# A pre-norm decoder layer: cross attention's output projection in three fp32r products, and the order of banks and turns in self-attention

## The chip, the cores and the metric

The kernel runs on one core of a Trainium2 chip. Its time is the device time of one execution in microseconds (us), lower is better. Five engines work side by side and wait for each other through semaphores: TensorE (PE; its weight loads are shown apart as PEld), VectorE (DVE), ScalarE (ACT), GpSimd (POOL) and SyncE (SP), which here only issues DMAs.

## The reference

Three sublayers on x of 32 x 64 x 512 float32, 2048 tokens in all, each with a residual and a layer norm in front:

```python
x = x + attn(_layernorm(x), Wq, bq, Wk, bk, Wv, bv, Wo, bo)        # 32 heads of 16, causal, over 64 positions
x = x + xattn(_layernorm(x), ctx_4096, Wq, bq, Wk, bk, Wv, bv, Wo, bo)
x = x + ffn(_layernorm(x), gate_w, up_w, down_w, fc1_w, fc2_w, expert_w, ln_gamma, ln_beta)
```

Cross attention works on (channels, positions) = (64, 512) of each batch item: its four projections are 64 x 64, each position attends to the 16 positions around it, in 8 heads of 8 channels, and the output goes through the 64 x 64 matrix Wo:

```python
dots = jnp.einsum('bhdt,bhdtw->bhtw', qh, k_win) * scale
attn = jax.nn.softmax(dots, axis=-1)
out = jnp.einsum('bhtw,bhdtw->bhdt', attn, v_win).reshape(B, C, T)
return _pointwise(Wo, bo, out)
```

## The kernel before

A tile is 128 tokens; there are 16. The program has three stages: self-attention (`attention_phase`, prefix `a_`), cross attention (`window_phase`, prefix `b_`) and the feed-forward part (`expert_phase`, prefix `c_`). The first two lie in one block, in which each engine has one queue written out by hand. The third is a block of its own, which no engine enters before all have finished the first.

**fp32r.** A product is either one fp32 product, or it is split: each operand is written as a high part in the type fp32r (an ACT copy rounds it) and a rest, also fp32r (the operand minus the high part, on DVE or POOL), and `split3` adds high x high, high x low and low x high into one PSUM bank. All large products are split before the change. Cross attention's output projection is one fp32 product.

**Banks.** PSUM has eight banks. Four hold scores. The other four are shared by the named units of a stage: `BANK` says which bank a unit has, and the order of its keys is the order in which the units use it. `work.wait_free` lets a writer wait until the unit before it on the same bank has been read, `wait_full` lets a reader wait for the writer, `wait_read` waits for the reader.

**Self-attention** handles two tiles (a "duo") at a time, d = 0 to 7, in two halves p = 0 and 1. Half 0 of a duo has on PE: scores, the output projection of the half before, V0 (values), then the K projections of the next duo (K0 to K2, 12 products each), the transposes of the probabilities (P00 to P03), K3, and `attend` (O0). ACT copies each K unit out twice (`k_out`, L330), takes the exponentials (L341) and copies each transposed unit out (`probT_out`, L348); DVE adds the bias to the values (`values_out`, L447), which frees V0's bank; POOL multiplies by the reciprocal sums (L287). Ahead of the first duo stands a prologue: the transposes of x (L566), K0 to K3 and Q0 to Q3 of duo 0, the transposes of duo 1.

**Cross attention** handles one tile a slot, i = 0 to 15, the slots 4 to 14 in a loop on most engines. PE's slot i is: `attend(i-1, 0)`, `scores(i, 0)`, transposes, `key(i+1)`, values, `attend(i-1, 1)`, `scores(i, 1)`, `turn_back(i-1)` (four transposes into unit Z, L1265), transposes, `query(i+1)`, values, `project(i-1)` (unit Y, L1271). `scores` (L1220) reads `kmask`, the keys laid out for masked heads. POOL writes it in `spread_keys` (L923, two instructions), into a single buffer, so that `spread_keys(i+1)` waits until `scores(i, 1)` has read it. PE waits for it ahead of the last product of `attend(i, 0)` (`before_scores`), with five further waits behind or beside it:

```python
def before_scores(m, p):
    if p == 0:
        work.wait_read(pe, "Q", m)
        wait(pe, kmask_ready, m + 1)
    for r in range(4):
        wait(pe, score_freed[r], 2 * m + p)
```

After the last slot PE has `turn_back(15)`, `project(15)` and the last two products of the expert weights (L1384), whose results ACT copies twice (L1391, L1393) and POOL subtracts (L1397); that is the last work of the block.

Of the kernel before, what the change touches and what calls it, by code (L numbers as in the profile page):

```python
# [8 lines left out]
P = 128  # L9
# [123 lines left out]
def attention_phase(nc, ctx, sems, psum, consts, x, wqT, bq, wkT, bk, wvT, bv, woT, bo, y, out, spare):  # L133
# [5 lines left out]
    def sem(name):  # L139
# [39 lines left out]

    BANK = {"Y1": 0, "V0": 1, "K0": 2, "K1": 3, "K2": 0, "P00": 3, "P01": 2, "P02": 0, "P03": 3, "K3": 1, "O0": 2,  # L180
            "Q0": 0, "Y0": 3, "V1": 1, "Q1": 2, "Q2": 0, "P10": 2, "P11": 3, "P12": 0, "P13": 2, "Q3": 1, "O1": 3,
# [68 lines left out]
    def gpsimd(pool, window):  # L250

        pool.memset(vbd[:], 0.0).then_inc(zeros_ready, 1)
        pool.memset(ident[:], 0.0).then_inc(const_step, 1)
# [40 lines left out]
        pool.wait_ge(pow_ready, 2)  # L294
        rstd_of(0)
        rstd_of(1)
        split_low("o")
# [18 lines left out]
    def scalar(act, window):  # L316
# [62 lines left out]
        for d in range(DUOS):  # L379
            more = d < DUOS - 1  # L380
            if not more:
                window.k_out(0)
                window.q_out(0)
            for r in range(3):
                exp(d, 0, r)
            if more:
                k_out(d + 1, 0)
            exp(d, 0, 3)
            if more:
                for c in range(1, 3):  # L390
                    k_out(d + 1, c)
            for r in range(4):
                probT_out(d, 0, r)
# [166 lines left out]
    def tensor(pe, window):  # L560
# [87 lines left out]

        pe.wait_ge(const_step, 11)
        for p in range(2):  # L650
            x_transposes(0, p)
        for name, halves in (("K", 1), ("Q", 3)):
            for c in range(4):
                transposed(0, name, c, halves)
# [3 lines left out]
        for d in range(DUOS):  # L658
# [11 lines left out]
            if more:  # L670
                for c in range(3):
                    transposed(d + 1, "K", c)
            for r in range(4):
                prob_transposes(d, 0, r)
# [28 lines left out]
def window_phase(nc, ctx, psum, consts, x, cond, w_four, b_four, bv, w_spare, attention, x_stored, y, out, early):  # L703
# [50 lines left out]
    o_rows = sb("o_rows", [P, 4, P])  # L754
    oT = sb("oT", [P, DIM])
    yo, y_stored = out.rows[:, 0, :], out.stored[0]

# [19 lines left out]
    w_lo, chi_ready, clo_ready = sem("w_lo"), sem("chi_ready"), sem("clo_ready")  # L777
    xhi_ready, xlo_ready = sem("xhi_ready"), sem("xlo_ready")
    kmask_ready = sem("kmask_ready")
    score_full = [sem(f"score_full{r}") for r in range(4)]  # L780
# [65 lines left out]
    def gpsimd(pool):  # L846
# [60 lines left out]
        def cond_low(m):  # L907
            wait(pool, chi_ready, m - 1)
            pool.tensor_tensor(c_hl[1][:], cin[:], c_hl[0][:].bitcast(F32), ALU.subtract).then_inc(clo_ready, 1)

        def rows_low(m):
            wait(pool, xhi_ready, m)
            pool.tensor_tensor(x_hl[1][:], xln[:], x_hl[0][:].bitcast(F32), ALU.subtract).then_inc(xlo_ready, 1)
# [14 lines left out]
        def slot(i):  # L928
            if isinstance(i, int) and i == 0:
                weights_low()  # L930
            elif real(i + 1):
                cond_low(i + 1)
            if real(i + 1):
                rows_low(i + 1)
            if real(i + 2):
                add_norm(i + 2)
            if real(i + 1):
                spread_keys(i + 1)
            if isinstance(i, int) and i in EXPERT_SLOTS:
                early.up_low(pool, EXPERT_SLOTS.index(i))  # L940
# [4 lines left out]
        def rest():  # L945
            steps(pool, slot, LAST - 2, LAST, first_full=5)
            for c in range(KC):
                early.lat_low(pool, c)
# [3 lines left out]
    def scalar(act):  # L952
# [49 lines left out]
        def oT_out(m):  # L1002
            work.wait_full(act, "Z", m)
            act.activation(oT[:], work.tile("Z")[:], ACT.Copy).then_inc(work.freed_sem("Z"), 1)

# [134 lines left out]
    def tensor(pe):  # L1140
# [127 lines left out]
        def project(m):  # L1268
            work.wait_read(pe, "Z", m)
            work.wait_free(pe, "Y", m)  # L1270
            pe.matmul(work.tile("Y")[:], w_two["o"], oT[:], start=True, stop=True).then_inc(work.full_sem("Y"), 1)  # L1271

# [600 lines left out]
```

## Time and profile before

| | |
|---|---|
| median of 3 runs | 812.06 us (811.54 to 814.03) |
| profiled execution, its own time | 815.7 us |
| its span, first to last instruction | 814.0 us |
| PE / PEld busy | 94% / 80% |
| DVE / ACT / POOL busy | 64% / 54% / 43% |
| mean granted TensorE clock | 0.983 |

The span is divided into self-attention (0 to about 302 us), cross attention (to about 554) and the feed-forward part (to 814). Busy is the share of time in which an engine has an instruction running; matmuls overlap, so that one of 280 ns may follow the other by 120 ns. Starts of matmuls, not their durations, tell how fast PE goes.

### The profile page before, as it was taken

How to read it: one execution, taken by the hardware profiler on the slowest of the kernel's cores; microseconds unless marked ns; L12 is line 12 of the kernel's file. 1: busy time of each engine (PE TensorE's matmuls, PEld its weight loads, DVE VectorE, ACT ScalarE, POOL GpSimd, SP SyncE). 2: the span in 40 equal slices, each digit the busy share in tenths (PEclk: the TensorE clock that was granted, in tenths of full speed). 3: DMA queues.
4: the chain of work that ended last, by engine and by line, in shares of the span. 5: the costliest groups of instructions: out<-in, count | busy, mean ns of one | idle time of the engine just before them, and what ended most of it. 6: DMA issues, size and time to landing. Idle time of an engine off the chain costs nothing. (4 is left out here: it accounts for less than half of the span.)

```text
span 814.0 us, 30685 instructions
## 1 busy us (share of the span) xinstructions
PE 763.0 (94%) x12967; PEld 651.2 (80%) x12967; DVE 521.1 (64%) x1104; ACT 437.3 (54%) x918; POOL 351.8 (43%) x399
## 2 busy tenths in 40 slices
PE   5899999999999888999999999996999999999996
PEld 5788787888888666888788887765898898898894
DVE  5768777787877786787777887634654355355342
ACT  5645443554545438999889888853432332332330
POOL 3423333442344344456444454313563463463452
PEclk9999999999999999999999999997999999999999
DMA  7110102022111102361322324205020120120110
GB/s 276 61 54 28 53 27 79 2 79 84 66 46 35 41 28 81 93 217 65 116 77 88 105 64 143 79 32 192 25 79 26 52 77 26 52 77 0 52 53 26
DMA packets 31598, 58.13 MB, mean 71 GB/s; under 512 B 3888, under 2 KB 4272, under 8 KB 31536
## 3 DMA queue, kind: packets, MB, share of 16 engines
q1 hardware_dynamic: 31536, 57.25, 21.1%
q8 instruction: 46, 0.75, 0.4%
q14 instruction: 16, 0.13, 0.0%
HBM read 44.65 MB, written 12.58 MB: 70 GB/s over the span
## 5 line engine op out<-in xcount | busy, mean ns | idle before, releaser
L287 POOL TENSOR_TENSOR a_stage<-a_stage,a_rs 128x512 f32<-128x512 f32 x64 | 65.6, 1043 | 111.2 <-DVE a_rs L467 111.0
L1566 ACT ACTIVATE c_relu<-bank 128x256 f32<-128x256 f32 x64 | 24.3, 380 | 101.0 <-PE bank L119 101.0
L1072 DVE TENSOR_REDUCE b_mx<-bank 128x8 f32<-128x384 f32 x128 | 67.5, 548 | 12.3 <-PE bank L1220 12.2
L119 PE MATMUL bank<-c_xT_hi,e_up_hi 128*128 128x256 f32 x256 | 72.3, 283 | 1.5 <-DVE c_xT_lo L1621 1.5
L119 PE MATMUL bank<-c_xT_lo,e_up_hi 128*128 128x256 f32 x256 | 72.2, 282 | 0.0
L119 PE MATMUL bank<-c_xT_hi,e_up_lo 128*128 128x256 f32 x256 | 72.1, 282 | 0.0
L999 ACT ACTIVATE b_probT<-bank 128x512 f32<-128x512 f32 x128 | 66.2, 607 | 9.0 <-PE bank L1233 8.9
L923 POOL TENSOR_TENSOR b_kmask<-b_k_flat,b_place_of 128x1024 f32<-128x1024 f32 x32 | 59.9, 1893 | 24.4 <-PE bank L1220 24.4
L341 ACT ACTIVATE a_stage<-a_stage 128x512 f32<-128x512 f32 x64 | 40.3, 630 | 53.4 <-DVE a_stage L459 53.0
L1076 DVE TENSOR_TENSOR b_prob<-bank,b_mx 128x384 f32<-128x384 f32 x128 | 67.2, 545 | 0.0
L1233 PE MATMUL bank<-ident,b_prob 128*128 128x128 f32 x512 | 62.5, 275 | 1.5 <-ACT b_vaug L986 1.5
L1233 PEld LDWEIGHTS bank<-ident,b_prob 128*128 128x128 f32 x512 | 56.0, 140 | 6.9 <-issue 6.5
L1511 POOL TENSOR_TENSOR c_hid_lo<-c_hidden,c_hid_hi 128x256 fp32r<-128x256 f32 x64 | 54.2, 859 | 15.5 <-ACT c_hid_hi L1570 15.2
L1255 PEld LDWEIGHTS bank<-b_vaug,b_probT 128*32 128x32 f32 x4096 | 41.3, 109 | 23.3 <-issue 19.5
L994 ACT ACTIVATE b_prob<-b_prob 128x384 f32<-128x384 f32 x128 | 58.6, 533 | 0.0
L1255 PE MATMUL bank<-b_vaug,b_probT 128*32 128x18 f32 x4096 | 46.7, 186 | 7.0 <-issue 6.1
L119 PEld LDWEIGHTS bank<-c_xT_hi,e_up_hi 128*128 128x128 f32 x256 | 48.9, 191 | 2.2 <-issue 1.9
L119 PE MATMUL bank<-c_down_hi,c_hid_hi 128*128 128x512 f32 x128 | 50.6, 396 | 0.0
L119 PE MATMUL bank<-c_down_lo,c_hid_hi 128*128 128x512 f32 x128 | 50.6, 395 | 0.0
L119 PE MATMUL bank<-c_down_hi,c_hid_lo 128*128 128x512 f32 x128 | 50.5, 395 | 0.0
L986 ACT ACTIVATE b_vaug<-bank 64x256 f32<-64x256 f32 x128 | 49.1, 384 | 1.1
L330 ACT ACTIVATE a_kT<-bank,a_bk_par,a_par_of 128x256 f32<-128x256 f32 x64 | 32.5, 560 | 31.1 <-PE bank L119 31.1
(217 smaller groups left out, 2179.7 us busy)
## 6 DMA issues: line engine op xcount, KB each, us to landing
a_xin<-in_x SPq DMA_DIRECT2D x8, 512.0 KB, 4.0
a_xres<-in_x SPq DMA_DIRECT2D x16, 256.0 KB, 3.5
after_attention<-a_yo SPq DMA_DIRECT2D x16, 256.0 KB, 2.0
b_xin<-after_attention SPq DMA_DIRECT2D x16, 256.0 KB, 2.8
b_xres<-after_attention SPq DMA_DIRECT2D x16, 256.0 KB, 2.9
b_cin<-in_ctx SPq DMA_DIRECT2D x16, 256.0 KB, 2.5
b_cin_v<-in_ctx SPq DMA_DIRECT2D x16, 256.0 KB, 2.6
after_window<-b_yo SPq DMA_DIRECT2D x16, 256.0 KB, 2.5
```

The lines of the kernel that those rows point to most:

```text
L119: last = pe.matmul(out, lhs(a, c), rhs(b, c), start=start and n == 0, stop=stop and n == len(passes) - 1)
L287: pool.tensor_tensor(prob[:, r], prob[:, r], rs[:, r].unsqueeze(2).to_broadcast([P, GH, SEQ]), ALU.mult).then_inc(prob_ready, 1)
L341: act.activation(prob[:, r], prob[:, r], ACT.Exp).then_inc(exp_done, 1)
L923: ins = pool.tensor_tensor(kmask[:, e:e + 2, PADL:PADL + DIM], k_flat[:].unsqueeze(1).to_broadcast([P, 2, DIM]), place_of[:, e:e + 2].unsq ...
L986: ins = act.activation(vaug[e * KROWS:(e + 1) * KROWS, v * 8 + h * 4:v * 8 + h * 4 + 4, :, e * XHD:(e + 1) * XHD], work.tile(u)[v * KROWS: ...
L994: act.activation(prob[p][:, r, :, 0:KEYS], prob[p][:, r, :, 0:KEYS], ACT.Exp).then_inc(exp_done, 1)
L999: act.activation(probT[:, r], work.tile(u)[:].rearrange("p (g t) -> p g t", t=P), ACT.Copy)\
L1072: dve.tensor_reduce(mx[:, r, :], scores_of(r), AX_X, ALU.max).then_inc(mx_ready, 1)
L1076: dve.tensor_tensor(prob[p][:, r, :, 0:KEYS], scores_of(r), mx[:, r].unsqueeze(2).to_broadcast([P, 2 * HQ, KEYS]), ALU.subtract)\
L1233: ins = pe.transpose(work.tile(u)[:, g * P:(g + 1) * P], prob[p][:, r, 2 * g:2 * g + 2, :], ident[:])
L1255: ins = pe.matmul(work.tile(u)[j * QB:(j + 1) * QB, at:at + VC], probT[:, r, 2 * s + pair, j * QB:(j + 1) * QB], vaug[:, blk, g, :], start ...
L1511: pool.tensor_tensor(hid[1][:, c, :], hidden[:, c % 2, :], hid[0][:, c, :].bitcast(F32), ALU.subtract)\
```

## The change

Four edits. Line numbers of the changed kernel are larger by 9 to 22 from the middle of the first stage on.

1. `project(m)` becomes a `split3` of Wo's parts, which exist already (`b_w_hi`, `b_w_lo`), with two new tiles `b_oT_hi` and `b_oT_lo`. ACT reads unit Z twice, once into `oT` and once into the high part, and frees it after the second copy. POOL subtracts (`out_low`), in slot i for tile i-1, between `add_norm(i + 2)` and `spread_keys(i + 1)`; for the last tile at the end. PE waits for that subtraction in place of the copy.
2. Self-attention's half 0: the units have other banks, P00 is transposed ahead of K2 and not behind it, and ACT's copies follow that order, with all four exponentials ahead of the K copies.
3. PE transposes the identity onto itself, 32 times ahead of the first transposes of x and 10 times behind them, into a score bank that nobody reads then (`turn_identity`). Its wait for `const_step` is divided: 4 for the identity, 11 (all constants) further down.
4. POOL clears `vbd` after the first `rstd_of`, not as its first instruction.

```diff
-    BANK = {"Y1": 0, "V0": 1, "K0": 2, "K1": 3, "K2": 0, "P00": 3, "P01": 2, "P02": 0, "P03": 3, "K3": 1, "O0": 2,
+    BANK = {"Y1": 0, "V0": 1, "K0": 2, "K1": 3, "P00": 2, "K2": 0, "P01": 3, "P02": 2, "P03": 1, "K3": 0, "O0": 3,
             "Q0": 0, "Y0": 3, "V1": 1, "Q1": 2, "Q2": 0, "P10": 2, "P11": 3, "P12": 0, "P13": 2, "Q3": 1, "O1": 3,
...
-        pool.memset(vbd[:], 0.0).then_inc(zeros_ready, 1)
...
         rstd_of(0)
+        pool.memset(vbd[:], 0.0).then_inc(zeros_ready, 1)
         rstd_of(1)
...
-        pe.wait_ge(const_step, 11)
+        def turn_identity(times):
+            for _ in range(times):
+                pe.transpose(score[3][:, 0:P], ident[:], ident[:])
+
+
+        pe.wait_ge(const_step, 4)
+        turn_identity(32)
         for p in range(2):
             x_transposes(0, p)
+        turn_identity(10)
+        pe.wait_ge(const_step, 11)
...
             values(d, 0)
             if more:
-                for c in range(3):
+                for c in range(2):
                     transposed(d + 1, "K", c)
-            for r in range(4):
+            prob_transposes(d, 0, 0)
+            if more:
+                transposed(d + 1, "K", 2)
+            for r in range(1, 4):
                 prob_transposes(d, 0, r)
...
+        def out_low(m):
+            wait(pool, work.freed_sem("Z"), work.before("Z", m) + 1)
+            pool.tensor_tensor(o_hl[1][:], oT[:], o_hl[0][:].bitcast(F32), ALU.subtract).then_inc(olo_ready, 1)
...
             if real(i + 2):
                 add_norm(i + 2)
+            if real(i - 1):
+                out_low(i - 1)
             if real(i + 1):
                 spread_keys(i + 1)
...
             steps(pool, slot, LAST - 2, LAST, first_full=5)
+            out_low(LAST)
...
             work.wait_full(act, "Z", m)
-            act.activation(oT[:], work.tile("Z")[:], ACT.Copy).then_inc(work.freed_sem("Z"), 1)
+            wait(act, olo_ready, m)
+            act.activation(oT[:], work.tile("Z")[:], ACT.Copy)
+            act.activation(o_hl[0][:], work.tile("Z")[:], ACT.Copy).then_inc(work.freed_sem("Z"), 1)
...
         def project(m):
-            work.wait_read(pe, "Z", m)
+            wait(pe, olo_ready, m + 1)
             work.wait_free(pe, "Y", m)
-            pe.matmul(work.tile("Y")[:], w_two["o"], oT[:], start=True, stop=True).then_inc(work.full_sem("Y"), 1)
+            split3(pe, work.tile("Y")[:], split_weights(3), lambda b, k: o_hl[b][:], 1).then_inc(work.full_sem("Y"), 1)
```

On POOL, the loop that holds slots 5 to 13 of cross attention stood before as follows (L38 and L90 are the loop's register arithmetic; L923 is `spread_keys`):

```order
L909 TENSOR_TENSOR b_cin_lo<-b_cin,b_cin_hi 128x512
L38 REGISTER_ALU
L913 TENSOR_TENSOR b_xln_lo<-b_xln,b_xln_hi 128x512
L38 REGISTER_ALU
L899 TENSOR_TENSOR b_veps<-b_mv,b_eps 128x1
L901 TENSOR_TENSOR b_rstd<-b_veps,b_pow_half 128x1
L38 ISA
L38 REGISTER_ALU
L923 TENSOR_TENSOR b_kmask<-b_k_flat,b_place_of 128x2x512 x2
```

In the changed kernel the same loop has the new subtraction (L926) between `add_norm` and `spread_keys` (now L940):

```order
L922 TENSOR_TENSOR b_cin_lo<-b_cin,b_cin_hi 128x512
L38 REGISTER_ALU
L930 TENSOR_TENSOR b_xln_lo<-b_xln,b_xln_hi 128x512
L38 REGISTER_ALU
L912 TENSOR_TENSOR b_veps<-b_mv,b_eps 128x1
L914 TENSOR_TENSOR b_rstd<-b_veps,b_pow_half 128x1
L38 ISA
L926 TENSOR_TENSOR b_oT_lo<-b_oT,b_oT_hi 128x512
L38 ISA
L38 REGISTER_ALU
L940 TENSOR_TENSOR b_kmask<-b_k_flat,b_place_of 128x2x512 x2
```

Both instructions of `spread_keys` now stand behind the subtraction, and with them behind its wait for ACT's second copy.

On ACT, half 0 of a duo of self-attention stood before as follows (L341 the exponentials, L330 two copies for each K unit, L348 a transposed unit's copy, L353 the copy of O0):

```order
L341 ACTIVATE a_stage<-a_stage 128x512 x3
L330 ACTIVATE a_kT<-bank,a_bk_par,a_par_of 128x256 x2
L341 ACTIVATE a_stage<-a_stage 128x512
L330 ACTIVATE a_kT<-bank,a_bk_par,a_par_of 128x256 x4
L348 ACTIVATE a_stage<-bank 128x512 x4
L330 ACTIVATE a_kT<-bank,a_bk_par,a_par_of 128x256 x2
L353 ACTIVATE a_oT_hi<-bank 128x512
```

In the changed kernel it is:

```order
L341 ACTIVATE a_stage<-a_stage 128x512 x4
L330 ACTIVATE a_kT<-bank,a_bk_par,a_par_of 128x256 x4
L348 ACTIVATE a_stage<-bank 128x512
L330 ACTIVATE a_kT<-bank,a_bk_par,a_par_of 128x256 x2
L348 ACTIVATE a_stage<-bank 128x512 x3
L330 ACTIVATE a_kT<-bank,a_bk_par,a_par_of 128x256 x2
L353 ACTIVATE a_oT_hi<-bank 128x512
```

The copy of K2 moved behind that of P00, the fourth exponential ahead of K0's copies.

## Rows read from the trace of the kernel before

**Rows 1.** Busy time by stretch: length, PE, PEld, DVE, ACT, POOL, clock, DMA, GB/s.

```profile
180.00:220.00 40.00, 39.34 (x647) 34.81 (x647) 29.96 (x62) 20.71 (x40) 13.79 (x15) 1.00 0.23 76
460.00:500.00 40.00, 38.97 (x1412) 33.00 (x1412) 30.78 (x69) 35.65 (x80) 18.24 (x17) 1.00 0.31 98
```

**Rows 2.** Timeline of PE, slots 6 and 7: start, length, instruction, count [idle before].

```profile
401.21 1.08 PE L1271 MATMUL bank<-b_oT,b_w 128*128 128x512 f32 x2
402.21 1.26 PE L1255 MATMUL bank<-b_vaug,b_probT 128*32 128x18 f32 x126
403.75 0.21 PE L1255 MATMUL bank<-b_vaug,b_probT 128*32 128x18 f32 x2 [0.28 <-issue]
407.05 0.48 PE L119 MATMUL bank<-b_cin_hi,b_w_hi 128*128 128x512 f32 x1
407.83 0.38 PE L1186 MATMUL bank<-b_w,b_cin_v 128*128 128x128 f32 x2
418.25 0.21 PE L1255 MATMUL bank<-b_vaug,b_probT 128*32 128x18 f32 x2 [0.28 <-issue]
```

**Rows 3.** Timeline of ACT in the same slots.

```profile
412.51 0.60 ACT L1004 ACTIVATE b_oT<-bank 128x512 f32<-128x512 f32 x1 [0.77 <-PE bank L1265]
413.00 2.06 ACT L999 ACTIVATE b_probT<-bank 128x512 f32<-128x512 f32 x4
```

**Rows 4.** Timeline of POOL in the same slots.

```profile
399.35 1.89 POOL L923 TENSOR_TENSOR b_kmask<-b_k_flat,b_place_of 128x1024 f32<-128x1024 f32 x1
404.99 1.27 POOL L909 TENSOR_TENSOR b_cin_lo<-b_cin,b_cin_hi 128x512 fp32r<-128x512 f32 x1 [3.75 <-ACT b_cin_hi L962]
406.22 1.29 POOL L913 TENSOR_TENSOR b_xln_lo<-b_xln,b_xln_hi 128x512 fp32r<-128x512 f32 x1
411.99 3.75 POOL L923 TENSOR_TENSOR b_kmask<-b_k_flat,b_place_of 128x1024 f32<-128x1024 f32 x2 [1.31 <-PE bank L1220]
```

**Rows 5.** Timeline of all engines at the end of the first block.

```profile
545.80 0.60 ACT L1004 ACTIVATE b_oT<-bank 128x512 f32<-128x512 f32 x1 [4.67 <-PE bank L1265]
546.45 1.12 PE L1271 MATMUL bank<-b_oT,b_w 128*128 128x512 f32 x2 [0.69 <-ACT b_oT L1004]
547.41 3.60 PE L1384 MATMUL bank<-e_tail_f,e_fc_f 128*128 128x512 f32 x8
552.38 1.26 POOL L1397 TENSOR_TENSOR e_lat_lo<-e_lat_f,e_lat_hi 128x512 fp32r<-128x512 f32 x1 [0.45 <-ACT e_lat_hi L1393]
```

**Rows 6.** Timeline of self-attention, half 0 of duo 1, and of duo 6.

```profile
71.24 1.03 PE L621 MATMUL bank<-ident,a_stage 128*128 128x128 f32 x8
71.44 1.02 ACT L330 ACTIVATE a_kT<-bank,a_bk_par,a_par_of 128x256 f32<-128x256 f32 x2 [0.42 <-PE bank L119]
72.61 1.11 PE L621 MATMUL bank<-ident,a_stage 128*128 128x128 f32 x8 [0.33 <-ACT a_kT L330]
...
247.71 1.11 PE L621 MATMUL bank<-ident,a_stage 128*128 128x128 f32 x8 [0.33 <-ACT a_kT L330]
```

**Rows 7.** Timeline of the prologue.

```profile
0.81 1.80 POOL L252 MEMSET a_vbd<- 128x2048 f32 x1 [0.29 <-POOLq L1864]
3.17 0.29 POOL L259 TENSOR_SCALAR_AFFINE_SELECT ident<-ident 128x128 f32<-128x128 f32 x1 [0.17 <-issue]
7.99 1.94 PE L566 MATMUL bank<-ident,a_xln 128*128 128x128 f32 x8 [7.99 <-DVE a_xln L431]
11.54 0.55 PE L119 MATMUL bank<-a_xT_hi,a_wk_hi 128*128 128x256 f32 x1 [1.61 <-DVE a_xT_lo L436]
...
14.66 0.28 PE L119 MATMUL bank<-a_xT_hi,a_wk_lo 128*128 128x256 f32 x1
...
16.32 0.19 POOL L276 TENSOR_TENSOR a_veps<-a_mv,a_eps 128x2 f32<-128x2 f32 x1 [9.05 <-DVE a_mv L425]
26.06 1.07 PE L566 MATMUL bank<-ident,a_xln 128*128 128x128 f32 x8 [0.66 <-ACT a_qT L336]
```

**Rows 8.** Timeline of PE around a stall in the scores of duo 2.

```profile
95.60 0.87 PE L610 MATMUL bank<-a_kT,a_qT 32*64 32x128 f32 x35 [1.41 <-issue]
```

More of the change, by code:

```diff
@@ L383, in scalar @@
                 window.q_out(0)
-            for r in range(3):
+            for r in range(4):
                 exp(d, 0, r)
             if more:
-                k_out(d + 1, 0)
-            exp(d, 0, 3)
+                for c in range(2):
+                    k_out(d + 1, c)
+            probT_out(d, 0, 0)
             if more:
-                for c in range(1, 3):
-                    k_out(d + 1, c)
-            for r in range(4):
+                k_out(d + 1, 2)
+            for r in range(1, 4):
                 probT_out(d, 0, r)
@@ L670, in tensor @@
             if more:
-                for c in range(3):
+                for c in range(2):
                     transposed(d + 1, "K", c)
-            for r in range(4):
+            prob_transposes(d, 0, 0)
+            if more:
+                transposed(d + 1, "K", 2)
+            for r in range(1, 4):
                 prob_transposes(d, 0, r)
@@ L755, in window_phase @@
     oT = sb("oT", [P, DIM])
+    o_hl = [ctx.enter_context(nc.sbuf_tensor(f"b_oT_{part}", [P, DIM], F32R, side="right")) for part in ("hi", "lo")]
     yo, y_stored = out.rows[:, 0, :], out.stored[0]
@@ L778, in window_phase @@
     xhi_ready, xlo_ready = sem("xhi_ready"), sem("xlo_ready")
+    olo_ready = sem("olo_ready")
     kmask_ready = sem("kmask_ready")
```

## The prediction

> **What bounds the kernel now.** I read the busy times by stretch first, then the timelines of PE, ACT and POOL over one slot of cross attention, over one duo of self-attention and over the prologue. In self-attention and in cross attention alike PE has work running for 39 of 40 us [rows 1]; in cross attention ACT is close behind (35.7 of 40) and POOL far off (18.2). A steady slot lasts 14.50 us, from PE's product at 403.75 to the same one at 418.25 [rows 2]. The reader is to see that ahead of that product PE stands idle for 0.28 us "on issue": it is the last of `attend`, with the six waits of `before_scores` in front, and all of them have been fulfilled by then: `spread_keys` began its second half at 399.35 and ended at 401.24 [rows 4], 2.2 us ahead of 403.47, where PE runs dry. So PE waits for nobody in a steady slot, but POOL's chain has a slack of 2.2 us only, and that is what the first edit touches.
>
> **Edit 1, PE's side.** Before, the projection takes PE from 401.21 to 402.21, 1.00 us. A split product of the same shape, that of the keys, takes it from 407.05 to 407.83, 0.78 us [rows 2]. That is 0.22 us a tile, 3.5 us over 16 tiles, if PE remains the bound.
>
> **Edit 1, the chain through POOL.** Follow one slot. ACT begins its copy of Z at 412.51; the next ACT copy of that shape begins 0.49 us later and each takes 0.60 [rows 3], so the second copy ends at 413.60. A release needs 0.05 to 0.1 us to be seen (ACT's copy ends at 546.40, PE starts at 546.45 [rows 5]); I take 0.08: POOL's subtraction begins at 413.68. The same subtraction of x, 128x512 into fp32r, begins 1.23 us after the one ahead of it and lasts 1.29 [rows 4]; so `spread_keys`, which now stands behind it, begins at 414.91 and not at 411.99. It takes 3.75 us [rows 4] and ends at 418.66. PE then still has the rest of its six waits ahead of the product. That costs 0.28 us of idle time when nothing is awaited; with the hop I take 0.35, which gives 419.01 in place of 418.25: **+0.76 us a slot**. It closes on itself: that product opens `scores(i, 0)`, and from there to Z in the same slot PE's work is unchanged (403.75 to 412.51, 8.76 us). In short the slot becomes 8.76 + 1.09 + 0.08 + 1.23 + 3.75 + 0.35 = 15.26 us. PE's 0.22 us from the cheaper product then only makes its wait longer, and is worth nothing. The key layout is put behind an `out_low` in slots 1 to 14, so 14 x 0.76 = 10.6 us.
>
> In slots 3 and 14 ACT has a copy of expert weights (128x1024, about 1.1 us) ahead of Z's, and in a steady slot it stands idle for only 0.77 us there [rows 3], so Z's copy comes 0.3 to 0.35 us late. There was slack for that; now it adds to the slot, 0.7 us in all. Slot 4 had a wait of 0.3 us on the same copies, which the longer slot takes up: net +0.4 us. Bounds of the whole term: with 0.05 us for each hop and 0.2 for the waits a slot costs 0.6, with 0.1 and 0.4 and a subtraction of 1.29 it costs 0.9. So 8.4 to 12.6 us, plus 0 to 0.7.
>
> What is queued behind: on PE everything; on POOL nothing urgent (the keys' rest follows 1 us and more later). Does the projection itself wait for POOL? The rest of o is ready at 413.68 + 1.28 = 414.96, `project` stands at 415.7; covered by 0.7 us. ACT's transposed copies start 0.49 us later (413.49); the bank of the queries is then free at 414.1, some 0.15 us after PE wants it; this is inside PE's new idle time and free.
>
> **Edit 1, the end of the block.** In slot 15 ACT works without a pause, so its second copy delays the last transposes by 0.5 us. Then PE waits for the projection of the last tile: before, copy 545.80 to 546.40, PE at 546.45 [rows 5]. Now copies to 546.89, POOL to 548.25, PE at 548.30: 1.85 us later. The last two weight products (from 547.41), ACT's copies and POOL's last subtraction (552.38) stand behind it, and the block ends with that subtraction. PE gives 0.2 us back through the cheaper product. Together 0.5 + 1.85 - 0.2 = +2.2 us, on the path that everything waits for. Bounds 1.5 to 2.7.
>
> **Edit 2, steady duos.** Before, P00 and P01 go from 71.24, and P02 should follow after 0.87 us (at the pace of 72.61 on, eight transposes in 0.87 us); it starts at 72.61, 1.37 us on: 0.50 us lost, released by ACT's K2 copy, which cannot begin before 71.44 because PE has only then finished K2, and P02 has K2's bank [rows 6]. After: K2's bank is taken next by K3, after three units of transposes (1.3 us after K2's end), and the copy takes 1.0 to 1.1: it just fits. P02 follows P00 on its bank with all of K2 between. P03 follows V0, freed by DVE at about 72.3 against a wish of 72.6; with the fourth exponential earlier DVE no longer waits for it. Each further change between transposes and products costs PE about 0.08 us. So I gain 0.42 us in each of the duos 1 to 6 (six such waits, the last at 247.71 [rows 6]): -2.5 us. Bounds 0 (another bank is now just late) and -3.0. In duo 0 POOL sets the pace of the transposes, in duo 7 too: 0 and +0.1.
>
> **Edits 2 to 4, the prologue.** Before, the K products begin at 11.54 and run at the lower clock level until about 14.6: the product at 11.54 takes 0.55 us, that at 14.66 is the first to take 0.28, as all later ones do [rows 7]. The level rose after PE had worked without a pause since 11.54. After, the identity, now ready at 3.46, is ready 1.7 us earlier, because `vbd`'s fill no longer holds POOL from 0.81 to 2.55 [rows 7]: at 1.8 us. Eight transposes take 1.94 us at the lower level and 1.07 at the upper [rows 7], about 0.22 and 0.11 each, so 32 turns end at 9.0 if the level never rises, at 7 to 8.5 if it rises as it did for the products; x is ready at 7.99. Then K0 could begin at about 11 and run at 2.4 GHz: 3 us of half speed give 1.5 us back. Against it stands the new table of banks, because K2, K3 and Q0 share bank 0: K3 must wait for K2's copies and Q0 for K3's (each a copy pair of 1.02 us and two hops, less what K3 had anyway), some 1.3 us twice, where only Q0 had followed K2; and the old waits for ACT's query copies (0.66 us ahead of 26.06 [rows 7], as much once before) go away, most of them. Step by step I get K0 full at 12.9, K2 at 15.8, its copies to 16.8, K3 to 18.4, copies to 19.5, Q0 to 21.0, Q3 to 25.4, transposes of duo 1 at 26.1: as before (26.06). I take **0**, bounds -0.7 and +3.5 (below). The fill of `vbd` (1.80 us) in its new place lies in the 9.05 us that POOL idles ahead of 16.32 [rows 7] and costs nothing; without that cover it would be 1.8 us on the second norm.
>
> Weighed against a rule: the row on which the saving hangs shows products raising the level, not transposes [rows 7]; transposes at the lower level are seen, a rise after transposes alone is not. If the turns raise nothing, the x transposes begin at 9.0 and end at 10.9, ten more turns end at 13.1, and K0 starts then, at the lower level, up to 3.3 us behind at the end of the prologue. The Trainium skill, page "TensorE: Matmul & The Clock Gate", section "Part 4: PE-mode transpose", says that the full clock does not engage for transposes, since they don't count as work in the same way; by that rule this would be the outcome.
>
> **Sum.** 0 (prologue) - 2.5 + 0.1 + 10.6 + 0.4 + 2.2 = +10.8 us. Against the profiled execution of 815.7 us (span 814.0) that is 826.5; that execution is 3.6 us above the median of 812.06, so on the median 822.9, and I say **823**.
>
> **Not in the sum.** PE stands still "on issue" for 1.41 us in the middle of the scores of duo 2, at 95.60 [rows 8], with nothing awaited, and I count seven such places of 0.5 to 2 us in the first two stages, two of them followed by a low clock. They sit at spots of the instruction stream; 42 more transposes with their weight loads move these spots. They may fall better or worse: 3 us either way.
>
> **Rivals.**
> *The chain through POOL hides.* If the delay of `spread_keys` (2.92 us) stays under its slack of 2.2 plus what is hidden of the waits, PE remains the bound and gains 3.5 us (less the last tile's). It decides at a subtraction or a second copy 0.8 us cheaper than its row. Then 812.06 - 2.5 - 3.3 + 2.2 = 808.5, faster. For it: ACT and POOL are far from full on average. Against it: every link has a row. 5 in 100.
> *The turns don't raise the clock.* The forecast plus 3.3: 826. For it: no rise after transposes alone is in the trace. 15 in 100.
> *The bank order is just late.* K2's copies or V0's reader come after PE in half 0, the 2.5 us don't appear: 825.5. 12 in 100, in part with the one before.
> *Part of the delay hides*, and the whole comes out near no change, 810 to 814: 3 in 100.
>
> **How the numbers follow.** The forecast as written has 65 in 100, with its own range 819 to 827 (chain term -2.2 to +2, the moving stalls 3). The rivals on the slow side reach to 829. Low end 817: the chain at its lower bound and the stalls in my favour. About 2 in 10 are left out beyond 817 to 829. A measurement of this kernel can tell about 0.3% (2.4 us) from no change; faster 0.05, same 0.03, slower 0.92.
>
> **What would show it.** In the changed profile: slots of 15.2 to 15.3 us; PE idle some 0.8 to 1.0 us ahead of the last product of `attend`; POOL's `spread_keys` beginning right behind the subtraction, that 0.08 us after ACT's second copy; the split projection at 0.78 us; no wait of 0.5 us in half 0's transposes; x's transposes at 8.0 and K0 at 11 with 0.28 us each. Slots of 14.3 us would prove me wrong outright.

## The result, and the profile after

Before 811.83 us (median of 4 runs, 811.54 to 814.03), after **829.90 us** (827.27 to 831.77): ratio 1.0212, 95% interval 1.0185 to 1.0238. The direction was forecast, the size was not: 823 was said, with 829 as the upper end. The profiled execution of the changed kernel took 829.2 us (span 827.4).

One slot of cross attention, from PE's product at 404.30 to the same one at 419.77, now lasts 15.47 us and not 14.50 [rows 2]. Timeline of PE after (start, length, instruction, count, [idle before <- what ended it]):

```profile
404.30 0.21 PE L1277 MATMUL bank<-b_vaug,b_probT 128*32 128x18 f32 x2 [1.22 <-POOL b_kmask L940]
...
416.43 0.48 PE L119 MATMUL bank<-b_oT_hi,b_w_hi 128*128 128x512 f32 x1
...
417.30 1.26 PE L1277 MATMUL bank<-b_vaug,b_probT 128*32 128x18 f32 x126
419.77 0.21 PE L1277 MATMUL bank<-b_vaug,b_probT 128*32 128x18 f32 x2 [1.22 <-POOL b_kmask L940]
```

The 0.28 us "on issue" of [rows 2] has become 1.22 us of waiting for POOL's key layout. The split projection takes 0.87 us, 416.43 to 417.30, where the fp32 one took 1.00. ACT, POOL and DVE in the same slot (answering to [rows 3, 4]):

```profile
413.08 0.60 ACT L1025 ACTIVATE b_oT<-bank 128x512 f32<-128x512 f32 x1 [0.79 <-PE bank L1287]
413.58 0.59 ACT L1026 ACTIVATE b_oT_hi<-bank 128x512 fp32r<-128x512 f32 x1
```

```profile
414.25 1.29 POOL L926 TENSOR_TENSOR b_oT_lo<-b_oT,b_oT_hi 128x512 fp32r<-128x512 f32 x1 [3.01 <-ACT b_oT_hi L1026]
415.49 3.94 POOL L940 TENSOR_TENSOR b_kmask<-b_k_flat,b_place_of 128x1024 f32<-128x1024 f32 x2
```

```profile
415.02 1.01 DVE L1098 TENSOR_TENSOR b_prob<-bank,b_mx 128x384 f32<-128x384 f32 x2
415.95 1.72 DVE L1087 TENSOR_SCALAR b_xln<-b_xin,b_mv,b_rstd 128x512 f32<-128x512 f32 x1
```

Follow the chain: the second copy ends at 414.17, the subtraction begins 0.08 later, the key layout 1.24 after that, and lasts 3.94 us, not 3.75 [rows 4]; PE goes on 0.34 us behind its end. The last row is the new thing: DVE's application of the norm runs beside the layout and takes 1.72 us. Before, it was this row, beside the last 0.36 us of the layout (411.99 to 415.74 [rows 4]):

```profile
415.38 0.65 DVE L1065 TENSOR_SCALAR b_xln<-b_xin,b_mv,b_rstd 128x512 f32<-128x512 f32 x1
```

The layout's two instructions after, one by one:

```profile
415.49 1.90 POOL L940 TENSOR_TENSOR b_kmask<-b_k_flat,b_place_of 128x1024 f32<-128x1024 f32 x1
417.34 2.08 POOL L940 TENSOR_TENSOR b_kmask<-b_k_flat,b_place_of 128x1024 f32<-128x1024 f32 x1
```

In the prologue, the fill of `vbd` and DVE's norm of x, after:

```profile
7.50 1.80 POOL L295 MEMSET a_vbd<- 128x2048 f32 x1
```

```profile
7.58 2.44 DVE L431 TENSOR_SCALAR a_xln<-a_xin,a_mv,a_rstd 128x512 f32<-128x512 f32 x2 [1.17 <-POOL a_rstd L277]
```

PE after, prologue and duo 0 (first the turns, then x's transposes, K0, K3 and Q0, then P00 of duo 0):

```profile
1.79 5.19 PE L651 MATMUL bank<-ident 128*128 128x128 f32 x32 [1.79 <-POOL ident L258]
9.64 1.10 PE L566 MATMUL bank<-ident,a_xln 128*128 128x128 f32 x8 [2.66 <-DVE a_xln L431]
...
12.62 0.35 PE L119 MATMUL bank<-a_xT_hi,a_wk_hi 128*128 128x256 f32 x1 [0.79 <-DVE a_xT_lo L436]
...
18.51 0.39 PE L119 MATMUL bank<-a_xT_hi,a_wk_hi 128*128 128x256 f32 x1 [1.11 <-ACT a_kT L330]
...
21.31 0.39 PE L119 MATMUL bank<-a_xT_hi,a_wq_hi 128*128 128x256 f32 x1 [1.11 <-ACT a_kT L330]
...
38.62 0.82 PE L621 MATMUL bank<-ident,a_stage 128*128 128x128 f32 x4 [2.27 <-POOL a_stage L286]
```

x's transposes begin at 9.64 (7.99 before [rows 7]), the two waits for ACT's copies are there, at 1.11 us each where 1.3 were worked out, and the transposes of duo 1 begin at 27.97 and not at 26.06 [rows 7]. In duo 0 the order with P00 ahead of K2 gathers all of PE's idle time for POOL in one piece of 2.27 us. The granted clock fell right behind it, to the lower of its two levels (1.2 GHz):

```profile
28.00:39.00 11.00, 8.73 (x127) 7.47 (x128) 9.44 (x18) 7.09 (x12) 7.31 (x4) 1.00 0.01 1
39.00:42.50 3.50, 3.50 (x19) 3.50 (x18) 3.24 (x10) 1.30 (x4) 2.64 (x4) 0.51 0.01 2
```

(Busy time by stretch, the columns of [rows 1]; the clock is 0.51 in the second.) Duo 1's half 0 has lost its wait of 0.33 us [rows 6]: PE goes into the transposes of P01 to P03 without a pause (twelve; the view ends behind ten of them).

```profile
73.01 0.63 PE L621 MATMUL bank<-ident,a_stage 128*128 128x128 f32 x4
...
74.92 1.25 PE L621 MATMUL bank<-ident,a_stage 128*128 128x128 f32 x10
```

The end of the first block, after (against [rows 5]):

```profile
557.61 0.59 ACT L1026 ACTIVATE b_oT_hi<-bank 128x512 fp32r<-128x512 f32 x1
558.27 1.26 POOL L926 TENSOR_TENSOR b_oT_lo<-b_oT,b_oT_hi 128x512 fp32r<-128x512 f32 x1 [12.88 <-ACT b_oT_hi L1026]
...
559.59 0.50 PE L119 MATMUL bank<-b_oT_hi,b_w_hi 128*128 128x512 f32 x1 [2.52 <-POOL b_oT_lo L926]
...
565.36 1.26 POOL L1419 TENSOR_TENSOR e_lat_lo<-e_lat_f,e_lat_hi 128x512 fp32r<-128x512 f32 x1 [0.45 <-ACT e_lat_hi L1415]
```

Profile against profile, the places come to: prologue +1.9, rest of duo 0 +1.3, duos 1 to 6 -0.44 each (-2.6), slots 14 x 0.97 = +13.6, end of the block +2.1; together +16.3. Measured is +13.4 on the span. The difference of -2.9 is a balance of larger pieces. Up to the first scores of cross attention (294.09 before, 286.89 after) the changed kernel is 7.2 us ahead, where these places give +0.6; from there to the end it is 20.6 us behind, where they give +15.7. Both profiled executions have stretches in which PE stands "on issue" (idle, with nothing awaited), some with a fall of the granted clock, and these stand at other places: five over 0.5 us in each. Before, one stretch of 6.8 us at the lower level, from 280.9 on, lay in self-attention; after, one of the same length, from 530.5 on, lies in slot 15, where PE stalls for 1.13 us. These stalls have moved, as in

```profile
131.68 0.98 PE L610 MATMUL bank<-a_kT,a_qT 32*64 32x128 f32 x48 [2.06 <-issue]
```

while the one at 95.60 [rows 8] is gone.

### The profile page after: what moved, and what is told of

Its sections match the earlier page's. It is cut to its first block and busy times, and to the rows that moved or that the text cites. A ratio compares the mean times of both kernels' runs of the same rounds, so it can differ in the third digit from the quotient of the medians.

```text
span 827.4 us, 30856 instructions
## 1 busy us (share of the span) xinstructions
PE 766.6 (93%) x13025; PEld 660.8 (80%) x13025; DVE 534.6 (65%) x1104; ACT 445.9 (54%) x934; POOL 374.0 (45%) x415
## 5 line engine op out<-in xcount | busy, mean ns | idle before, releaser
L341 ACT ACTIVATE a_stage<-a_stage 128x512 f32<-128x512 f32 x64 | 40.2, 630 | 65.9 <-DVE a_stage L459 65.6
L1255 PE MATMUL bank<-ident,b_prob 128*128 128x128 f32 x512 | 67.8, 284 | 2.1 <-ACT b_vaug L1006 1.5
L1255 PEld LDWEIGHTS bank<-ident,b_prob 128*128 128x128 f32 x512 | 58.9, 146 | 10.1 <-issue 9.6
L940 POOL TENSOR_TENSOR b_kmask<-b_k_flat,b_place_of 128x1024 f32<-128x1024 f32 x32 | 62.4, 1974 | 0.0
L1533 POOL TENSOR_TENSOR c_hid_lo<-c_hidden,c_hid_hi 128x256 fp32r<-128x256 f32 x64 | 54.4, 863 | 15.7 <-ACT c_hid_hi L1592 15.4
L926 POOL TENSOR_TENSOR b_oT_lo<-b_oT,b_oT_hi 128x512 fp32r<-128x512 f32 x16 | 20.5, 1284 | 73.2 <-ACT b_oT_hi L1026 73.2
```

What stands on the lines that cost most here:

```text
L341: act.activation(prob[:, r], prob[:, r], ACT.Exp).then_inc(exp_done, 1)
L940: ins = pool.tensor_tensor(kmask[:, e:e + 2, PADL:PADL + DIM], k_flat[:].unsqueeze(1).to_broadcast([P, 2, DIM]), place_of[:, e:e + 2].unsq ...
L1255: ins = pe.transpose(work.tile(u)[:, g * P:(g + 1) * P], prob[p][:, r, 2 * g:2 * g + 2, :], ident[:])
L1533: pool.tensor_tensor(hid[1][:, c, :], hidden[:, c % 2, :], hid[0][:, c, :].bitcast(F32), ALU.subtract)\
```

## The experiments

Each ratio is against the kernel before, run on the same chip.

**1. Which edit costs.** Edit 1 alone on the kernel before, and edits 2 to 4 without it.

> The kernel before with edit 1 alone (split projection, second ACT copy, POOL's subtraction ahead of the key layout). Theory A, the chain through POOL sets the slot: the slot is 15.47 us as in the changed kernel, not 14.50, so 14 x 0.97 = 13.6 us, plus 2.2 at the end of the block: +15 to +17 us against the kernel before, 827 to 829. Rival B, the chain is worth the 0.76 us that I predicted and the rest of the loss lies in self-attention: 10.6 + 0.4 + 2.2 = +13, 825. Rival C, most of the loss is in edits 2 to 4: under +8.

> The changed kernel without edit 1: banks, turns and the place of the fill alone. Theory A: slots of 14.50 us again; the prologue 1.9 us and duo 0 1.3 us later than before, seven duos 0.44 us shorter each, so on like stalls +0.1 us, and with the stalls of the instruction stream moved 809 to 815, ratio 0.997 to 1.004. Rival C (the loss is in these edits): over 818.

`only1`: 829.61 us against 812.25, ratio 1.0209 (1.0161 to 1.0257), slots of 15.43 us. `no1`: 811.55, ratio 0.9987 (0.9956 to 1.0019), slots of 14.47 to 14.50. The whole loss is edit 1's; edits 2 to 4 together can't be told from nothing. `no1` lies inside the expected 809 to 815, `only1` 0.6 us above the expected 827 to 829.

**2. The place of the subtraction.** All the work stays. The subtraction goes behind the key layout, and so that nobody waits for it, the projection moves on PE to the next slot. Not shown: the old `project(i - 1)` at the end of PE's slot goes, and on DVE `y_out(i - 1)` goes behind `o_out(i, 0)`:

```diff
             if real(i + 1):
                 spread_keys(i + 1)
+            if real(i - 1):
+                out_low(i - 1)
...
                 attend(i - 1, 0)
+                if real(i - 2):
+                    project(i - 2)
                 scores(i, 0)
```

> The changed kernel with POOL's subtraction behind the key layout, and the projection of a tile moved to the next slot on PE (behind the first attend) and behind the next copy of O0 on DVE, so that nobody waits for it. All the work of the change is still done. Theory A (what costs is the place of the subtraction ahead of the key layout): slots of 14.3 to 14.5 us, which is 14 x 1.0 to 1.2 us less than the changed kernel: 813 to 817. Rival D (what costs is the added work itself, as ACT is near full and POOL's work slows DVE wherever it stands): slots of 15 us or more, over 822.

Measured 823.29 us, ratio 1.0148 (1.0101 to 1.0195). Slots of 14.62 us: the key layout is no longer behind anything, and 0.85 us a slot come back. Of the 0.12 us that stay, the transposes behind `turn_back` take 0.17 us more (1.83 for 1.66), and the rest of the slot gives back 0.05. The move of the projection wasn't tried by itself; in the changed kernel PE doesn't wait ahead of the projection (416.43), so that the move has little to give back by itself. The slot came out as theory A says; the time as a whole did not (813 to 817 expected). Its profiled execution, 821.55 us, has seven stalls "on issue" over 0.55 us of idle time, more than any other kernel here (the changed kernel five); five of them lie ahead of slot 4 and behind slot 13, where slots are written out one by one, one more such slot on PE than in the changed kernel. That these make the whole difference was not shown.

**3. Is it the second copy?** The kernel before with that copy alone:

```diff
-            act.activation(oT[:], work.tile("Z")[:], ACT.Copy).then_inc(work.freed_sem("Z"), 1)
+            act.activation(oT[:], work.tile("Z")[:], ACT.Copy)
+            act.activation(o_high[:], work.tile("Z")[:], ACT.Copy).then_inc(work.freed_sem("Z"), 1)
```

> The kernel before with the second ACT copy of Z alone, into a tile that is not read: the projection is the fp32 product as before, POOL's order as before. In behind2 the transposes behind turn_back took 0.17 us longer than before (1.83 against 1.66), which I put down to that copy. If so, slots of 14.6 to 14.7 us here and +2 to +3 us in all. If the copy costs nothing, 14.50; if it is the main cost of the change, over 15.

Slots of 14.65 us; 815.20 against 812.10, ratio 1.0036 (1.0008 to 1.0064). The copy costs 0.15 us a slot where PE is the bound. The transposes behind `turn_back` take 1.83 us for 1.66 here too, as ACT's copies of them stand behind the second copy of Z.

**4. How long is POOL's slack?** The kernel before with one and with three subtractions of POOL ahead of each key layout (shown: three).

```diff
                 wait(pool, score_full[3], 2 * m)
+                for n in range(3):
+                    pool.tensor_tensor(spare_out[n][:], k_flat[:], k_flat[:], ALU.subtract)
```

> The kernel before, with one more 128x512 subtraction of POOL (1.23 us, its result is never read) ahead of each key layout from tile 1 on, behind that layout's own wait. Theory A (a slack of 2.2 us ahead of the key layout's end): 1.23 us is inside the slack, slots stay at 14.50 us, total within 2 us of the kernel before, the norm on DVE may take longer beside the layout. Rival G (there is no such slack, or POOL's work costs time wherever it stands): slots of 14.8 to 15.7, +4 to +17 us.

> The same with three such subtractions (3.69 us). Theory A: the first 2.2 us are free and the rest is paid in full; by the chain the slot is 8.24 (from PE's product to the release of the keys) + 3.69 + 3.95 (the layout beside the norm) + 0.35 = 16.2 us, so 14 x 1.7 = +24 us, 836. Rival G (in proportion to the work): three times what pad1 costs.

One: slots of 14.50 us, ratio 1.0006 (0.9987 to 1.0025). Three: slots of 15.52 us, ratio 1.0261 (1.0221 to 1.0300). POOL and PE with three:

```profile
399.38 3.04 POOL L924 TENSOR_TENSOR b_spare<-b_k_flat 128x512 fp32r<-128x512 f32 x3 [1.30 <-PE bank L1223]
402.38 3.93 POOL L926 TENSOR_TENSOR b_kmask<-b_k_flat,b_place_of 128x1024 f32<-128x1024 f32 x2
```

```profile
406.65 0.21 PE L1258 MATMUL bank<-b_vaug,b_probT 128*32 128x18 f32 x2 [1.30 <-POOL b_kmask L926]
```

A slack and then payment in full, as theory A says, but the size expected for three was wrong: slots of 16.2 us and 836, for 15.52 and 831.76. My price for a subtraction was off: with one tile as both operands it takes 1.00 us and not 1.23. The delay is 3.00 + 0.18 (the longer layout) = 3.18 us, less a slack of 2.2, which gives 0.98; measured 1.02. Only these two lengths, 1.0 and 3.2 us, were tried; that the payment begins at 2.2 follows from the second.

**5. The missing 0.2 us a slot.** DVE's norm ahead of the softmax and not behind it:

```diff
+            if real(i + 2):
+                apply_norm(i + 2)
             softmax_of(i, 1)
-            if real(i + 2):
-                apply_norm(i + 2)
```

> The changed kernel with DVE's application of the norm (apply_norm) ahead of the softmax of half 1 and not behind it, so that it no longer runs beside POOL's key layout; all the work is done. Theory A2 (of the 0.97 us a slot, 0.76 is the chain and 0.20 the second half of the key layout, which is slower while that DVE instruction runs beside it): the key layout takes 3.75 us again and not 3.94, the norm 0.5 to 0.7 and not 1.72, slots of 15.25 to 15.3 us, 14 x 0.2 = 2.8 us less than the changed kernel, about 827. Rival (the 0.20 has another cause, ACT or PE): slots stay at 15.47.

Slots of 15.25 us, on the spot; 823.87 us, ratio 1.0128 (1.0091 to 1.0165). The time as a whole came down further than the expected 827: 14 x 0.22 = 3.1 us are in the slots. Its profiled execution also lacks the fall of the clock in duo 0; the rest of the surplus wasn't traced.

```profile
411.12 1.28 POOL L926 TENSOR_TENSOR b_oT_lo<-b_oT,b_oT_hi 128x512 fp32r<-128x512 f32 x1 [2.99 <-ACT b_oT_hi L1026]
412.36 3.75 POOL L940 TENSOR_TENSOR b_kmask<-b_k_flat,b_place_of 128x1024 f32<-128x1024 f32 x2
```

```profile
408.67 0.54 DVE L1087 TENSOR_SCALAR b_xln<-b_xin,b_mv,b_rstd 128x512 f32<-128x512 f32 x1
```

```profile
416.46 0.21 PE L1277 MATMUL bank<-b_vaug,b_probT 128*32 128x18 f32 x2 [1.03 <-POOL b_kmask L940]
```

The layout takes 3.75 us again, the norm 0.54 and not 1.72, and 0.19 of the 0.22 us a slot are the layout's. They are the two engines in each other's way.

**6. The prologue: the fill and the turns.** The changed kernel with the fill of `vbd` earlier, then the same without the turns:

```diff
+        pool.memset(vbd[:], 0.0).then_inc(zeros_ready, 1)
         pool.wait_ge(pow_ready, 2)
         rstd_of(0)
-        pool.memset(vbd[:], 0.0).then_inc(zeros_ready, 1)
```

```diff
-        turn_identity(32)
...
-        turn_identity(10)
```

> The changed kernel with POOL's fill of vbd moved up into the time in which POOL waits for its constant (about 4.2 to 6.6 us), so that it no longer runs beside DVE's first application of the norm. Theory E (the two slow each other down): that DVE instruction, 2.44 us in the changed kernel and 1.00 before, takes 1.0 to 1.2 again, the transposes of x begin at 8.0 to 8.3 and not at 9.64, and the first duo comes 1.2 to 1.6 us earlier. Rival F (DVE's instruction is long for its own reason, such as a late operand): it stays at 2.4. On the whole time 0 to -2 us against the changed kernel, less than the moving stalls may hide.

> The run vbd_early without the 42 turns of the identity. Theory T (the turns raise the clock, transposes alone suffice): with them the products of K0 began at 10.87 us at 0.28 us each; without them the first ten or more products take 0.41 us and follow one another by 0.21 and not 0.12, K0 starts at about 11, and the end of the prologue is 0.5 to 1.5 us later (less than the clock's 1.5, since the waits for bank 0 take up a part). Rival (the level would have risen anyway): no difference. On the whole time within 3 us, where the stalls of the instruction stream, moved by 84 records, count for more.

`vbd_early`: 828.22 us, ratio 1.0186 (1.0137 to 1.0235). Its DVE:

```profile
7.27 1.00 DVE L431 TENSOR_SCALAR a_xln<-a_xin,a_mv,a_rstd 128x512 f32<-128x512 f32 x2 [1.17 <-POOL a_rstd L277]
```

1.00 us again; x's transposes begin at 7.88, the scores of duo 0 at 27.21 (28.97 in the changed kernel, 27.06 before). Against the changed kernel's 829.90 the 1.76 us can't be seen in the time as a whole. `noturns`: 830.33 us, ratio 1.0202 (1.0165 to 1.0239), scores of duo 0 at 28.99. The turns are worth 1.78 us there, a little more than I expected. PE's first products without and with them:

```profile
11.55 0.55 PE L119 MATMUL bank<-a_xT_hi,a_wk_hi 128*128 128x256 f32 x1 [1.61 <-DVE a_xT_lo L436]
11.90 0.42 PE L119 MATMUL bank<-a_xT_lo,a_wk_hi 128*128 128x256 f32 x1
12.12 0.42 PE L119 MATMUL bank<-a_xT_hi,a_wk_lo 128*128 128x256 f32 x1
```

```profile
10.87 0.36 PE L119 MATMUL bank<-a_xT_hi,a_wk_hi 128*128 128x256 f32 x1 [0.79 <-DVE a_xT_lo L436]
11.06 0.28 PE L119 MATMUL bank<-a_xT_lo,a_wk_hi 128*128 128x256 f32 x1
11.18 0.28 PE L119 MATMUL bank<-a_xT_hi,a_wk_lo 128*128 128x256 f32 x1
```

The turns don't hold the level in every execution. In `no1`, with the same turns, PE waited 1.92 us for x behind them, and the granted clock was at the lower level again (0.51) from 9.70 to 13.10: x's transposes and the ten further turns went at half pace, and K0 began at 13.23, 0.61 us later than in the changed kernel. There PE had waited 2.66 us at that place and the level did not fall.

```profile
9.62 1.89 PE L566 MATMUL bank<-ident,a_xln 128*128 128x128 f32 x8 [1.92 <-DVE a_xln L431]
11.30 2.17 PE L651 MATMUL bank<-ident 128*128 128x128 f32 x10
```

**7. The prologue's banks.** Without edit 1, the fill early, and a table in which K3 follows K1 and not K2:

```diff
-    BANK = {"Y1": 0, "V0": 1, "K0": 2, "K1": 3, "P00": 2, "K2": 0, "P01": 3, "P02": 2, "P03": 1, "K3": 0, "O0": 3,
+    BANK = {"Y1": 0, "V0": 1, "K0": 2, "K1": 3, "P00": 2, "K2": 0, "P01": 3, "P02": 1, "P03": 2, "K3": 3, "O0": 1,
```

> The changed kernel without edit 1, with the fill of vbd early, and with another table of banks in self-attention: P02 on bank 1, P03 on 2, K3 on 3, O0 on 1, so that in the prologue K3 follows K1 and Q0 follows K2 with a unit between. If the two waits of 1.1 us each in the prologue are due to K2, K3 and Q0 on one bank, they go away: the first duo begins 2 us or more earlier than in vbd_early (27.21), the steady duos keep 15.9 to 16.0 us each; against the kernel before 0 to -5 us, about 808. If P02 on bank 1 is late behind V0's reader, duos are 0.1 to 0.3 us longer and it comes out at 809 to 812.

The two waits are gone and the scores of duo 0 begin at 25.38, 1.83 us ahead of `vbd_early`. But half 0 of a steady duo is as long as before (58.42 to 74.83, 16.41; before 59.82 to 76.18, 16.36; the changed kernel 15.92). Of the difference of 0.49 us to the changed kernel 0.36 is K3's wait for P01's copy, which ACT makes behind K2's: K3 begins 0.44 us after the start of the transpose ahead of it, there 0.08.

```profile
72.10 0.39 PE L119 MATMUL bank<-a_xT_hi,a_wk_hi 128*128 128x256 f32 x1 [0.17 <-ACT a_stage L348]
```

My expectation of 15.9 to 16.0 for it was wrong. Ratio 0.9983 (0.9957 to 1.0008), 811.22 against 812.90: 2.2% ahead of the changed kernel's 829.9, and not to be told from the kernel before.

**8. The rest on DVE.** The three products stay; ACT copies Z once into the high part, DVE subtracts from PSUM, POOL has nothing to do with it. `rest_on_dve` is the changed kernel with that, `o_low` standing behind the third of four maxima of the softmax of half 1. `dve_rest2` has it one step earlier, and the fill and the table of banks of experiment 7 in self-attention as well.

```diff
+        def o_low(m):
+            wait(dve, ohi_ready, m + 1)
+            dve.tensor_tensor(o_hl[1][:], work.tile("Z")[:], o_hl[0][:].bitcast(F32), ALU.subtract)\
+               .then_inc(work.freed_sem("Z"), 1)
```

> The changed kernel with the rest of o taken by DVE straight from PSUM (unit Z minus the high part, one 128x512 instruction of about 0.6 us, inside the softmax of half 1), so that ACT copies Z once and POOL has nothing to do with it; the three products stay. If the loss lies in the second ACT copy and POOL's subtraction ahead of the key layout: slots of 14.4 to 14.6 us, the end of the block 1 us or more earlier than in the changed kernel, 810 to 815. If it lies in the split product: slots of 15 us or more, over 820.

> The run banks with the split projection added, its rest taken by DVE from PSUM as in rest_on_dve, but one softmax step earlier (behind the first subtraction of the maximum, at about 1.46 us after the softmax begins). In rest_on_dve PE's fourth transpose waited 1.02 us for it; one step is 0.93 us, so the wait should be 0.1 to 0.2 us. Slots of 14.5 to 14.6 us, the end of the block at most 1 us later than in banks: against the kernel before -3 to +2 us, 809 to 814, with the three products in place. If the wait doesn't shrink, slots of 15.5 and 825.

The first try has slots of 15.53 us (14.4 to 14.6 expected) and 826.09 us, ratio 1.0156 (1.0123 to 1.0188). I had looked at the bank's reader and not at its next writer: P03 has Z's bank.

```profile
415.24 0.63 PE L1261 MATMUL bank<-ident,b_prob 128*128 128x128 f32 x4 [1.02 <-DVE b_oT_lo L1104]
```

One softmax step earlier:

```profile
412.64 0.63 PE L1261 MATMUL bank<-ident,b_prob 128*128 128x128 f32 x4 [0.20 <-DVE b_oT_lo L1104]
```

Slots of 14.72 us, 816.55 us, ratio 1.0053 (1.0030 to 1.0076), again worse than expected (14.5 to 14.6, 809 to 814). With three products and the better prologue it is still 0.5% behind the kernel before, and no form of the three products tried here was ahead of it. The slot is 0.81 us shorter than in the first try; within a slot the two kernels differ in the place of that one DVE instruction alone, and PE's wait for it is 0.82 us shorter.

## Why the prediction was wrong

**The step that failed.** The time was forecast at 823, at most 829, and is 829.90: 6.9 us more than said. The mechanism held, PE waits for POOL's key layout, but two terms were too small, both by a step that now runs beside another engine's work: "14 x 0.76", where the layout was priced at 3.75 us and takes 3.94, so that a slot costs 0.97; and the prologue's "0", in which the fill of `vbd` "costs nothing" and costs 1.65 us at x's transposes. A fall of the clock in duo 0 (+1.3) had no term. Together these are 6.1 us; against them the 0.4 for slots 3 and 14 did not come. The last 1 to 2 us stay open.

- *Chain through POOL, +0.76 a slot*: measured +0.97. All its links hold within 0.05 us (second copy to subtraction 0.08, subtraction to layout 1.24, end of layout to PE 0.34) but one: the layout takes 3.94 and not 3.75. I read 3.75 from a slot in which DVE's norm ran beside its last 0.36 us only, and did not ask what else moves beside a step that I move. Experiment 5 takes that one overlap away and gets 15.25 against my 15.26. The term is short by 14 x 0.21 = 2.9 us. The Trainium skill, page "SBUF — State Buffer", section "SBUF: two separate sides", says that GpSimd and, for some kinds of its instructions, DVE take one shared pair of ports, which whoever starts first keeps for the whole instruction while the other blocks. The trace agrees: the layout's first half lasts from 415.49 to 417.39, the norm begins at 415.95 and ends at 417.67, 0.3 us behind that half, and the second half takes 2.08 us and not 1.89; meanwhile DVE's instructions that read PSUM keep their 0.55 us beside POOL. In `pad1` the norm begins beside the layout's second half instead (411.76) and takes 1.65 us, and the layout stays at 3.75. I had not weighed this rule.
- *Prologue, 0 (-0.7 to +3.5)*: measured +1.9, inside its bounds. That the fill of `vbd` "costs nothing" was wrong by 1.65 us, for the same reason: I had looked for what waits for POOL and not for what runs beside it (run `vbd_early`: 1.76 us at the scores of duo 0). So of the 1.9 us nearly all is the fill's, and that the rest comes to 0 holds. The two waits of bank 0 were worked out as 1.3 us each and are 1.11; taking them away gives 1.83 us (experiment 7). The turns raise the level; the rival that they don't is refuted (32 turns in 5.19 us, no 32 x 0.22 = 7.0; K0 at 0.28 each; `noturns` 1.78 us later). That the level then stays up until K0 is not sure: in `no1` it did not.
- *Duo 0, 0*: measured +1.3. POOL sets the pace there as I said, and the +1.3 is the fall of the clock: 3.4 us at the lower level. It can't be put down to the new order, in which PE waits for POOL in one piece of 2.27 us and not in four of 0.34 to 0.81. `vbd_early` has that order and no fall there, and starts the scores of half 1 at 42.99 (before 42.86). And `copy_only` has the order before, with waits of 0.84, 0.34 and 0.34, and the same fall:

```profile
39.00:42.50 3.50, 3.50 (x16) 3.13 (x17) 1.56 (x6) 1.42 (x3) 2.59 (x4) 0.51 0.00 0
```

  Of the fourteen profiled kernels five of nine with the new order have it, and one of five with the old. Whether the order makes it likelier was not shown; without the fall the order costs duo 0 nothing.
- *Steady duos, -2.5*: -0.44 each, right. *Slots 3 and 14, +0.4*: not there. Slot 3 lost 0.3 us more than a steady slot and slot 4 as much less, as I said, but slot 14 lasts 15.36 us: its copy of Z is 0.33 late, but no norm runs beside its layout (3.75), and PE goes on 0.10 us behind it and not 0.34. *End of the block, +2.2*: the last transposes of slot 15 take 0.48 longer, and from the first product of the last expert weights (L1384, now L1406) to the end of POOL's last subtraction it is 12.01 before and 13.68 after, +1.67; right.
- *PE's 0.22 us* is 0.13 in place (0.87 against 1.00), of no account as I said; it also means that even a version that hides the chain, like experiment 2, had little to win.
- *Stalls, 3 us either way*: I counted seven over 0.5 us in the first two stages; the trace has five on PE. Between the two profiled executions they and the falls of the clock are a balance of -2.9 (duo 0's fall is counted above). Between the medians the difference is 18.1 us and not 13.4, because the profiled execution before was 3.6 us above the median that I started from, and the changed kernel's is 0.7 below its own. The places add up to 16.3, run `only1` with its slots of 15.43 to 14 x 0.93 + 2.1 = 15.1 (17.4 between medians, with an interval of 8 us across). The last 2 us stay open, between stalls and low clock.

**What was right.** That PE, nearly full, would come to wait for POOL, which stands idle more than half of the time; where; behind which instruction; and that there is a slack, of 2.2 us, within which a delay costs nothing (experiment 4: 1.0 us free, 3.18 us cost 1.02).

## What to carry to other kernels

When a step is put into a queue, ask what it makes late and also what will then run *beside* it: take its duration from a row in which the same neighbour overlaps, on the DVE and POOL pair above all. An idle engine may still end the chain: its slack is the time from the end of its step to the moment the reader runs dry, and of a delay longer than that everything beyond it is paid. A profiled execution has stalls and falls of the clock of its own, here several us between two of them: compare stretch by stretch, and the whole only between medians.

## What the runs showed of the hardware

- A DVE instruction from SBUF to SBUF (TENSOR_SCALAR, 128x512) takes 0.54 us alone, and 1.72 beside POOL's layout; beside a POOL fill, two of them take 2.44 and not 1.00. The POOL layout loses 0.2 us, of 3.75 alone.
- Transposes alone raise TensorE's clock: the turns follow one another by 0.21 us up to about 4.8 us and by 0.11 then. All eight kernels with the turns show it, at 4.75 us (`vbd_early`) to 7.62 (`behind2`), though all begin them at 1.8. The Trainium skill, page "TensorE: Matmul & The Clock Gate", section "Part 4: PE-mode transpose", says that the full clock doesn't engage for them; here it does. Until that rise the granted clock in the profile reads 1.00, though PE goes at half its later pace; the pace of the rows tells, not the column.
- PE's stalls "on issue" often stand at the same instructions of the stream, but not always: in `noturns` they stand at the places of the kernel before (98.5, 117.7 and 136.5 us, for 95.6, 114.7 and 133.8), with the turns ahead at others (128.9 and 179.8 in `vbd_early`). But in `copy_only` and `pad3`, where PE has the self-attention of the kernel before unchanged, they are at 79.2 and 132.5, and at 77.9 and 131.5, and `banks`, with the turns, has none over 0.5 us ahead of 306. Those over 0.5 us last up to 2.3. What causes them stays open.
- A POOL subtraction 128x512 takes 1.23 us with two different operands and 1.00 with one tile as both.
